# Moving the input side of a recurrent layer one batch further ahead in a software pipeline

## What was changed

The input side (statistics, normalization, transpose, convolution, projection) becomes a stage of its own, "pre", which works two batches ahead of the inverse where "front" works one ahead. Front begins at the norms, in the first half of the turn. The projection's two halves stand behind group 26 and between WT and Uv. Ahead of the first turn, batch 0 passes through pre, and then batch 0 through front while batch 1 passes through pre; the next-to-last turn has no pre. The bank bookkeeping is written per turn.

```diff
-FRONT_AT = {1: ["stats"], 3: ["normalize"], 4: ["xT"], 5: ["conv3", "conv2"], 7: ["conv1", "conv0"],
-            8: ["silu"], 10: ["proj"], 11: ["norms"], 13: ["beta"], 15: ["keys"], 17: ["tq", "gates"],
-            19: ["gram00", "gram01"], 20: ["gram02", "gram03"], 21: ["X0_0"], 24: ["gram10", "gram11"],
-            25: ["gram12"], 27: ["gram13", "X0_1"]}
+FRONT_AT = {3: ["norms"], 5: ["beta"], 9: ["keys"], 11: ["tq", "gates"], 13: ["gram00", "gram01"], 15: ["gram02", "gram03"],
+            17: ["X0_0"], 18: ["gram10", "gram11"], 20: ["gram12", "gram13"], 22: ["X0_1"]}
+PRE_AT = {10: ["stats"], 12: ["normalize"], 14: ["xT"], 16: ["conv3", "conv2"], 19: ["conv1", "conv0"], 21: ["silu"], 26: ["proj0"]}
 DELTA_ORDER = [("scan", "start")]
 for g, group in enumerate(INVERSE):
     DELTA_ORDER += [("inverse", group)] + [("scan", w) for w in SCAN_AT.get(g, ())] + [("front", w) for w in FRONT_AT.get(g, ())]
-DELTA_ORDER += [("inverse", "WT"), ("inverse", "Uv")]
+    DELTA_ORDER += [("pre", w) for w in PRE_AT.get(g, ())]
+DELTA_ORDER += [("inverse", "WT"), ("pre", "proj1"), ("inverse", "Uv")]
...
-LAST_MIX = parts(FFN_ORDER, [("omix0", ["proj", "norms", "beta"]), ("omix1", CONVOLVED[KEYS:])])
+LAST_MIX = parts(FFN_ORDER, [("omix0", ["proj0", "proj1"]), ("omix1", [])])
...
-                delta_turn(delta[0], 0, "", None, None, 0, 1, front_part)
-            delta_turn(delta[1], 0, "", 0, None, 1, 0)
-            for i in range(B // 2 - 1):
-                delta_turn(delta[2], i, "a", 2 * i + 1, 2 * i, 2 * i + 2, 1)
-                delta_turn(delta[2], i, "b", 2 * i + 2, 2 * i + 1, 2 * i + 3, 0)
+                if front_part:
+                    delta_turn(delta[0], 0, "", None, None, None, 1, front_part, pre=0)
+                elif "omix1" in ffn_part:
+                    if before_keys:
+                        before_keys()
+                    delta_turn(delta[1], 0, "", None, None, 0, 1, pre=1)
+            delta_turn(delta[2], 0, "", 0, None, 1, 0, pre=2)
+            for k in range(1, B - 1):
+                delta_turn(delta[2 + k], 0, "", k, k - 1, k + 1, k % 2, pre=k + 2 if k + 2 < B else None)
...
                     elif what == "norms":
-                        moved(dve, jobs, f"proj0{tag}", i)
-                        moved(dve, jobs, f"proj1{tag}", i)
+                        for b in (6, 7):
+                            dve.wait_ge(free[b], jobs.begin(b, i) + CREDIT[b])
...
-                    elif what == "proj":
-                        pe.wait_ge(hT_ready, front + 1)
-                        for t in range(NT):
-                            o = out_of(f"proj{t}")
-                            done(pe.matmul(o[:, 0:NPR], hT[:, P * t:P * t + P], dW[:, :], start=True, stop=True), f"proj{t}")
+                    elif what in ("proj0", "proj1"):
+                        pe.wait_ge(hT_ready, pre + 1)
+                        t = int(what[4])
+                        done(pe.matmul(out_of(what)[:, 0:NPR], hT[:, P * t:P * t + P], dW[:, :], start=True, stop=True), what)
```

More of the change, by code:

```diff
@@ L110 @@
     DELTA_ORDER += [("inverse", group)] + [("scan", w) for w in SCAN_AT.get(g, ())] + [("front", w) for w in FRONT_AT.get(g, ())]
-DELTA_ORDER += [("inverse", "WT"), ("inverse", "Uv")]
+    DELTA_ORDER += [("pre", w) for w in PRE_AT.get(g, ())]
+DELTA_ORDER += [("inverse", "WT"), ("pre", "proj1"), ("inverse", "Uv")]
 DELTA_BANKS = {"S1": [("S1", 4)], "ws1": [("ws1", 5)], "S2": [("S2", 4)], "ws2": [("ws2", 5)], "S3": [("S3", 4)],
                "ws3": [("ws3", 5)], "out": [("o0", 5), ("o1", 4)], "turn": [("yT", 5)], "residual": [("fin", 4)],
-               "WT": [("WT0", 5), ("WT1", 0)], "Uv": [("Uv", 4)], "xT": [("xT", 6)], "proj": [("proj0", 7), ("proj1", 6)],
+               "WT": [("WT0", 5), ("WT1", 0)], "Uv": [("Uv", 4)], "xT": [("xT", 6)], "proj0": [("proj0", 7)], "proj1": [("proj1", 6)],
                "tq": [("tq0", 7), ("tq1", 6)]}
@@ L136 @@
 FIRST_INPUTS = {"xT", "low", "gate", "pv0", "pv1", ("top", 0), ("top", 1)}
-CONVOLUTION = {"stats", "normalize", "xT", "conv3", "conv2", "conv1", "conv0", "silu"}
 LAST_ATTENTION = parts(FFN_ORDER, [(("scores", 3), ["stats"]), (("scores", 4), ["normalize"]), (("values", 1), ["xT"]),
@@ L143 @@
                                    (("scores", 7), ["silu"])])
-CONVOLVED = [what for stage, what in DELTA_ORDER if stage == "front" and what not in CONVOLUTION]
-KEYS = CONVOLVED.index("keys")
-LAST_MIX = parts(FFN_ORDER, [("omix0", ["proj", "norms", "beta"]), ("omix1", CONVOLVED[KEYS:])])
+LAST_MIX = parts(FFN_ORDER, [("omix0", ["proj0", "proj1"]), ("omix1", [])])
 LAST_INVERSE = parts(DELTA_ORDER, [(INVERSE[0], ["stats"]), (INVERSE[1], ["normalize"]), (INVERSE[3], ["xT"]), (INVERSE[4], ["low", "gate"]),
@@ L407, in build @@
         ffn = [ffn_phase(setup.end)]
[L408 to L411, removed]
+        delta = [Jobs([("xT", 2)] + [job for job in delta_jobs(("pre",), "") if job[0] != "xT"], ffn[0][-1].end, 1)]
+        delta.append(Jobs(delta_jobs(("front", "pre"), ""), delta[-1].end, 1))
+        delta.append(Jobs(delta_jobs(("inverse", "front", "pre"), ""), delta[-1].end, 1))
+        for k in range(1, B - 1):
+            stages = ("inverse", "scan", "front", "pre") if k + 2 < B else ("inverse", "scan", "front")
+            delta.append(Jobs(delta_jobs(stages, ""), delta[-1].end, 1))
         delta.append(Jobs(delta_jobs(("inverse", "scan"), "") + EARLY_BANKS, delta[-1].end, 1))
@@ L441, in layer @@
                 turn(ffn[0][3], 0, None, None, B - 1, B - 2, ffn_part)
-                delta_turn(delta[0], 0, "", None, None, 0, 1, front_part)
+                delta_turn(delta[0], 0, "", None, None, None, 1, front_part, pre=0)
             for ffn_part, front_part in LAST_MIX:
                 turn(ffn[0][4], 0, None, None, None, B - 1, ffn_part)
-                if before_keys and "keys" in front_part:
-                    before_keys()
-                delta_turn(delta[0], 0, "", None, None, 0, 1, front_part)
-            delta_turn(delta[1], 0, "", 0, None, 1, 0)
-            for i in range(B // 2 - 1):
-                delta_turn(delta[2], i, "a", 2 * i + 1, 2 * i, 2 * i + 2, 1)
-                delta_turn(delta[2], i, "b", 2 * i + 2, 2 * i + 1, 2 * i + 3, 0)
+                if front_part:
+                    delta_turn(delta[0], 0, "", None, None, None, 1, front_part, pre=0)
+                elif "omix1" in ffn_part:
[3 more added lines that the diff above has]
+            delta_turn(delta[2], 0, "", 0, None, 1, 0, pre=2)
+            for k in range(1, B - 1):
+                delta_turn(delta[2 + k], 0, "", k, k - 1, k + 1, k % 2, pre=k + 2 if k + 2 < B else None)
             turn = ffn_turns[1]
             for inverse_part, front_part in LAST_INVERSE:
-                delta_turn(delta[3], 0, "", B - 1, B - 2, None, 1, inverse_part)
-                turn(delta[3], 0, 0, 0, None, None, front_part)
+                delta_turn(delta[-2], 0, "", B - 1, B - 2, None, 1, inverse_part)
+                turn(delta[-2], 0, 0, 0, None, None, front_part)
             for scan_part, front_part in LAST_SCAN:
-                delta_turn(delta[4], 0, "", None, B - 1, None, 0, scan_part)
+                delta_turn(delta[-1], 0, "", None, B - 1, None, 0, scan_part)
                 turn(ffn[1][0], 0, None, 0, None, None, front_part)
@@ L547, in ffn_turn @@
                 return turn_of
-            layer(sp, (ffn_turn(0), ffn_turn(1)), lambda *turn: None)
+            layer(sp, (ffn_turn(0), ffn_turn(1)), lambda *turn, **more: None)
             cut = (B - 1) * NT
@@ L630, in masks, with delta_turn @@
                 pool.sem_inc(masks_done, 1)
-            def delta_turn(jobs, i, tag, inverse, scan, front, s, part=None):
+            def delta_turn(jobs, i, tag, inverse, scan, front, s, part=None, pre=None):
                 AA, XX = AA_of[1 - s], XX_of[1 - s]
@@ L636, in delta_turn @@
                         continue
+                    if stage == "pre" and pre is not None and what == "stats":
+                        pool.wait_ge(var_ready, pre + (B + 1))
+                        pool.tensor_tensor(rstd[:, :], vare[:, :], neg_half16[:, 0:NT], ALU.pow).then_inc(rstd_ready, 1)
                     if stage == "front" and front is not None:
[L638 to L641, removed]
+                        if what == "norms":
                             pool.wait_ge(ss_ready, front + 1)
@@ L742, in by_head, with pre_step @@
                     return ap.rearrange("p n (h d) -> p n h d", d=width)
-                def front_step(what):
-                    AA, qkp, vb, gn = AA_of[1 - s], qkp_of[1 - s], vb_of[1 - s], gn_of[1 - s]
-                    beta = sg[:, :, v_w:v_w + HD]
+                def pre_step(what):
                     if what == "stats":
-                        layer_stats(front)
+                        layer_stats(pre)
                     elif what == "normalize":
-                        normalize(front, front + B, xn, 0)
```

(49 more changed lines are left out.)

## The program it belongs to

```python
h = silu(sum(conv_w[:, i] * xp[:, i:i + L, :] for i in range(4)))   # input side
q, k = l2norm(h @ Wq), l2norm(h @ Wk)        # 4 heads of 16
v, g = h @ Wv, h @ Wg                         # 4 heads of 32
beta = sigmoid(h @ Wb)
# per head, in chunks of 64 rows:
kb = kc * bc[:, None]
A = tril(kb @ kc.T, -1)
U = solve_triangular(eye + A, vc * bc[:, None] - kb @ S, lower=True)
o = qc @ S + tril(qc @ kc.T) @ U
S = S + kc.T @ U
# then
out = (o * rsqrt(mean(o * o) + eps) * norm_w * silu(g)) @ Wo
```

## The kernel as it stood

| | before |
|---|---|
| median of 3 runs | 1142.58 us (1133.64 to 1146.65) |
| profiled execution, its own time / span in the trace | 1145.6 us / 1143.6 us |
| mean granted TensorE clock | 0.937 |
| TensorE matmul busy | 1028.9 us (90%) |
| VectorE busy | 721.3 us (63%) |
| ScalarE busy | 542.3 us (47%) |
| GpSimd busy | 268.4 us (23%) |
| first to last inverse matmul (line 1401) | 449.7 to 718.8 us |

### Profiler output for the unedited kernel

One profiled execution on the slowest core, in us unless ns is written; L12 is line 12 of the kernel. 1 busy time (PEld: TensorE's weight loads), 2 busy tenths in 40 slices (PEclk: granted clock), 3 DMA queues, 4 the chain that ended last, 5 costly groups with the idle time before them and its releaser, 6 DMA issues.

```text
span 1143.6 us, 32154 instructions
## 1 busy us (share of the span) xinstructions
PE 1028.9 (90%) x13722; PEld 818.9 (72%) x13722; DVE 721.3 (63%) x1447; ACT 542.3 (47%) x1104; POOL 268.4 (23%) x271
## 2 busy tenths in 40 slices
PE   4879999999999967889899888788999999999994
PEld 3668778777787745677677776666777777877873
DVE  4766776877768624556555556356768777787621
ACT  2255564655646532333332333145646556466552
POOL 7102322232223211111110111111223322242211
PEclk9999999999999996898888898679999999999997
DMA  5010000100001000000000001001001010010101
GB/s 121 5 20 7 20 15 12 25 7 20 18 10 24 7 6 2 2 3 3 3 2 3 2 3 18 4 2 20 18 10 25 7 20 20 7 25 7 21 7 42
DMA packets 50347, 16.90 MB, mean 15 GB/s; under 512 B 40864, under 2 KB 50208, under 8 KB 50208
## 3 DMA queue, kind: packets, MB, share of 16 engines
q1 hardware_dynamic: 49392, 14.46, 6.0%
q10 hardware_dynamic: 816, 0.39, 0.1%
HBM read 3.04 MB, written 1.05 MB: 4 GB/s over the span
## 4 chain that ended last, share of the span: by engine, by line
PE 71%; DVE 14%; issue 6%; ACT 5%; POOL 3%; DMA 0%; SPq 0%; POOLq 0%; DVEq 0%; ACTq 0%
PE bank L1244 10%; PE bank L1401 10%; PE bank L1221 6%; PE bank L1288 6%; PE bank L1249 4%; PE bank L1230 4%; PE bank L1232 4%; PE bank L1231 4%; DVE negm L908 3%; PE bank L1212 2%; POOL vm L643 2%; DVE qkl L902 2%; PE bank L1214 2%; PE bank L1213 2%; ACT yT L1090 2%
## 5 line engine op out<-in xcount | busy, mean ns | idle before, releaser
L908 DVE TENSOR_REDUCE negm<-bank 128x2 f32<-128x512 f32 x256 | 164.5, 684 | 84.3 <-PE bank L1221 84.1
L1020 ACT ACTIVATE PT<-bank 128x512 f32<-128x512 f32 x256 | 151.7, 600 | 43.5 <-PE bank L1232 35.1
L1033 ACT ACTIVATE qkh<-bank 128x512 fp32r<-128x512 f32 x128 | 76.8, 600 | 139.0 <-PE bank L1214 137.0
L668 POOL TENSOR_TENSOR bdv<-mixT,own_half 128x512 f32<-128x512 f32 x64 | 84.5, 1353 | 247.0 <-DVE mixT L897 247.0
L675 POOL TENSOR_TENSOR bdo<-maskP,own 128x512 f32<-128x512 f32 x64 | 98.9, 1575 | 158.2 <-DMA maskP<-maskT 158.2
L1244 PE MATMUL bank<-PT,v 128*32 128x256 f32 x2048 | 127.3, 389 | 1.6 <-ACT PT L1020 1.6
L902 DVE TENSOR_TENSOR qkl<-bank,qkh 128x512 fp32r<-128x512 f32 x128 | 87.9, 687 | 60.2 <-ACT qkh L1033 57.9
L1230 PE MATMUL bank<-qkh,keyh 128*128 128x512 f32 x256 | 112.5, 439 | 4.6 <-issue 4.1
L1026 ACT ACTIVATE attn<-bank 128x256 f32<-128x256 f32 x128 | 69.9, 653 | 95.2 <-PE bank L1244 95.2
L1244 PEld LDWEIGHTS bank<-PT,v 128*32 128x32 f32 x2048 | 89.9, 167 | 30.9 <-issue 15.2
L1221 PE MATMUL bank<-xTh,qkh 128*128 128x256 f32 x512 | 97.3, 308 | 13.1 <-DVE negm L908 12.4
(11 more groups left out here) (214 smaller groups left out, 1864.1 us busy)
## 6 DMA issues: line engine op xcount, KB each, us to landing
pvT<-pv SPq DMA_DIRECT2D x256, 32.0 KB
qkh<-nmT SPq DMA_DIRECT2D x128, 2.0 KB, 1.7
maskP<-maskT SPq DMA_DIRECT2D x64, 32.0 KB, 1.8
x<-L_attn_hidden_states SPq DMA_DIRECT2D x1, 896.0 KB, 9.1
out<-x SPq DMA_DIRECT2D x1, 896.0 KB, 4.8
bdv<-L_ffn_Wq SPq DMA_DIRECT2D x1, 512.0 KB, 4.7
bdv<-L_ffn_Wk SPq DMA_DIRECT2D x1, 512.0 KB, 6.9
bdv<-L_ffn_Wv ACTq DMA_DIRECT2D x1, 256.0 KB, 5.8
```

Of the source, the lines that this page charges most:

```text
L908: dve.tensor_reduce(negm[:, :, h], bank[b][:, :].rearrange("p (n j) -> p n j", n=NT), X, ALU.max, negate=True).then_inc(free[b], 1)
L1020: act.activation(PT[:, slot:slot + 2, t, :], read(f"ST{c}{t}")[:, :].rearrange("p (a i) -> p a i", a=2), ACT.Exp, scale=DH ** -0.5).then_i ...
```

## Expected

TensorE was taken to bound the kernel, busy for nearly the whole of a recurrent turn. From 1142.6 us, plus 3 for six turns, plus 5 for the prologue, minus 2 for the first turn: about 1149 us, range 1126 to 1168.

## Measured

Slower: a run takes 0.95% more time than it did.

The changed kernel takes 1152.55 us (median of 16 runs, 1145.4 to 1158.71); the kernel before took 1141.69 us in the 16 runs beside it. The ratio is 1.0095 (95% interval 1.0073 to 1.0116): about 1% slower.

What follows compares the result with a forecast made beforehand.

Steps and rivals of the forecast that it cites:

- clump on VectorE: Mid-turn, keys, statistics and gates queue behind the square, ahead of the third mask: about 1.9 us idle a turn.
- The price of the turns: Recurrent layer: about 1.9 us idle from queued VectorE steps against 0.6 us; net 0.5 us a turn, 3 us in six.
- The gap at the turn's start: TensorE's 1.50 us gap shortly after a turn's first matmuls, put down to issue, with slow matmuls behind; expected to stay.
- Prologue and first turn: Ahead of the first turn, one more convolution in the open costs 5 us; the first turn, without scan, returns 2 us.
- The strongest way to the other side: Turn-start gap hangs on late keys and grams, goes with its slow matmuls: about 4 us a turn, 1125 us; over 1% faster 0.25.

## Afterwards

### Why the prediction was right in its total and where its terms were off

The prediction was 1149 us by a clump on VectorE and a longer prologue; measured are 1152.55 us, 10.9 us above before where 6.4 us were forecast. The main cause of the measured outcome is where the change put the steps of the front and of the new stage inside the turn. With both back at the groups where they had stood, and the projection still two batches ahead, the kernel took 1127.3 us (ratio to before 0.9872): the placement costs 25 us, and the rest of the change gains 15 us. With the new places TensorE idles 32.4 us in six turns and its matmuls take 178.7 us, with the old places 15.4 and 166.3 us, in the kernel before 18.6 and 186.5 us. A longer prologue with the old places, by 3.9 us, takes a little of the difference back.

- **The clump on VectorE, right.** The forecast said that keys, statistics and gates, queued on VectorE behind the square of the layer's output, delay the third mask of the inversion, so that it ends about 5.4 us after the square begins. It ends 5.3 us after (square at 561.43, mask from 566.27 for 0.42 us), and the matmuls behind it wait 0.63 us.
- **The price of the turns, too small: the step that missed.** The forecast was 0.5 us a turn net, 3 us in six turns; measured are 6.0 us (205.1 to 211.1 us), and idle time alone grew by 13.8 us. The forecast counted the clump alone, about 1.9 us of idle time in a turn, and there it held: the keys' transposes waited 1.13 us behind the square and the matmuls behind the mask 0.63 us. It left out what the moved steps do further on. The transpose of the next input waited 0.89 us for a gram's mask on VectorE, and ScalarE's copies stood behind a tanh that waits for VectorE's convolution (0.64 us). Moving the statistics, keys and gates elsewhere took the waits at the clump away and let the last one grow to 1.89 us (1159.3 us in all).
- **The gap at the turn's start, wrong.** It was forecast to stay at 1.5 us with slow matmuls behind it. It was 1.5 to 2.0 us in the six turns before and fell to between 1.0 and 1.4 us, because one half of the projection stands between WT and Uv, the steps of short matmuls there: with both halves ahead of WT the gap was 1.6 to 2.2 us again, and the kernel took 1160.9 us.
- **The clock, not forecast.** In three of the six turns it did not fall at all; the time at the lower clock fell from about 55 to about 31 us, and the matmuls took 7.9 us less, of which about 1.6 us is the stage that the sixth turn lacks. So the clock hid not quite half of the new waits. That the shorter gap did this is not shown: with the gap back at 1.6 to 2.2 us the time at the lower clock was again about 31 us. That the total came out near is in part luck, as a term left out on the one side met one left out on the other.
- **Prologue and first turn, right in size.** One convolution more ahead of the first turn was forecast at 5 us, a first turn without scan at -2 us; the traces have +5.8 and -2.0 us. These come from the two traces alone, no run isolated them.
- **The strongest way to the other side** was 1125 us, if the gap at the turn's start hung on the late keys and grams and went with them, its slow matmuls too. The size was right, the condition was not: in the changed kernel, with keys and grams early, the gap stayed at 1.0 us or more. Gap and slow matmuls went where keys and grams are late, the new stage's first steps early and the projection at the turn's end, and those kernels take 1124 to 1127 us.

Neither placement is the cause alone. Moving only the new stage back ahead gave 1148.6 us (ratio 1.0033), moving only the front back (norms, keys, gates, grams) gave a ratio of 0.9991, both together 0.9872. Each half measure has its own wait: in the first the input's transpose waits behind the norms on VectorE, in the second the third mask waits up to 1.9 us behind statistics and norms. A theory that only counts VectorE's work in each half of the turn failed: it forecast 1135 us for the first and 1155 us or more for the second.

Open: what the gap behind a turn's first matmuls is. With the last grams ahead of the short steps but the projection in mid-turn it was 1.5 to 2.0 us (the kernel before), with both projection halves there but early grams 1.6 to 2.2 us in five turns, with one half between WT and Uv 1.0 to 1.4 us. With grams and projection both at the turn's end it is at most 0.9 us, and in one of the six turns only. No other engine is seen to be waited for in it, and it opens inside a group of matmuls, where the program has no wait. Timeline of TensorE in the kernel before:

```profile
580.34 0.54 PE L1401 MATMUL bank<-aT,bdv 64*64 64x64 f32 x11
582.38 0.85 PE L1401 MATMUL bank<-aT,bdv 64*64 64x64 f32 x21 [1.50 <-issue]
```

The Trainium skill, Runtime: NRT & Kernel Launch, Instruction fetch mechanics, says that instructions come in blocks of 16 KiB by a DMA queue of the sequencer's own, mostly hidden. The trace agrees on the blocks (111 packets of together 1.82 MB on one instruction queue in both kernels); whether they are hidden here no run shows.

### What to carry to other kernels

A step moved in a list that all engines follow moves in every in-order queue: for each one, look at what stands behind it on its engine and which matmul waits for that, not only at its own result. A free stretch on an engine helps only the steps whose inputs are there and that no mask or copy has to wait behind; a copy out of PSUM behind a tanh, which waits for a convolution, is such a chain over three engines. And when a change does two things, time each alone: here a gain of 15 us was handed in together with a loss of 25 us.

### What the runs showed of the hardware that was not expected

- TensorE's granted clock was not the same from turn to turn, although all kernels have nearly the same matmuls in a turn: their busy time in six turns is 164.5 to 186.5 us, of which some 2 us is work (the sixth turn without a new stage, an estimate from the turns at a granted clock of 1.00). With front and new stage at their old places and no wait over 0.95 us the granted clock was 1.00, the upper of the two levels (1.2 and 2.4 GHz), for six turns; in the changed kernel, with several waits of 0.6 to 1.4 us in a turn, it was 1.00 in three turns and then 0.91, 0.91 and 0.76.
- The length of the longest wait does not settle it: with only the front moved back the second turn kept a granted clock of 1.00 with a wait of 1.91 us in it, while in the kernel before the clock fell in all six turns, behind gaps of 1.5 to 2.0 us. What decides it no run here shows.
- Thirty-two weight loads and thirty-two small matmuls of WT take 0.46 us together, 7 ns each; the gap at the turn's start opens about 1.9 us after the first of them in the kernel before. Elsewhere in the turn sixteen weight loads and sixteen matmuls of the inverse take 0.61 us, 19 ns each, so the gap comes soon after the densest instructions.
